# A two-layer attention and mixture-of-experts kernel: the router of the first feed-forward as a chain of its own

## The chip, the cores and the metric

One core of one Trainium2 chip runs the whole program. The metric is the device time of the kernel in microseconds (us). The kernel before took 1378.07 us, the median of three runs (1376.67 to 1379.87).

## What is computed

The input `x` has 16 sequences of 128 tokens with 256 features, 2048 tokens in all, and so has the context. Two layers follow each other; each is a mixing step and a feed-forward, each with a layer norm ahead and a residual sum behind. The mixing steps are long convolutions over the sequence, and the second feed-forward begins with attention. The first feed-forward is where the change is:

```python
logits = jnp.einsum('th,eh->te', x, gate_w)          # 16 experts
scores = jax.nn.softmax(logits, axis=-1)
topk_w, topk_idx = jax.lax.top_k(scores, K)          # K = 2
combine = jnp.sum(jax.nn.one_hot(topk_idx, E) * topk_w[..., None], axis=1)
gu = jnp.einsum('th,ehj->etj', x, w_gate_up)         # 256 -> 2 x 176 for each expert
h = _swiglu(gu, I)
y = jnp.einsum('eti,eih,te->th', h, w_down, combine)
gu_s = x @ shared_gate_up                            # 256 -> 2 x 352
y = y + _swiglu(gu_s, SI) @ shared_down              # the shared expert
```

Here `x` is normalized, `_swiglu` is `silu(first half) * second half`, and the result is added to the residual stream.

## The kernel before, in words

Five engines run programs of their own, each strictly in the order in which it is written, and wait for each other with semaphores. TensorE (`pe`) multiplies and transposes into eight banks of PSUM; VectorE (`dve`), ScalarE (`act`) and GpSimd (`pool`) work on the results; SyncE (`sp`) issues most transfers. There is no planner: the order of the lines is the order of the work.

The 16 blocks of 128 tokens are handled in four groups `g` of four blocks. For each group the first feed-forward does two things.

- The *router*. VectorE normalizes the four blocks into a buffer of rows `HR0` (`rows`), with the token's number behind the features. TensorE transposes them one by one into banks 6 and 7, alternating (L999), ScalarE copies each transpose to `hTa` (L771), and TensorE multiplies by the gate weights (L1006, the logits, bank 6). VectorE finds the largest two of 16 for each token (`picks`, L1399 to L1410), ScalarE makes the exponentials of the gates (L757), TensorE counts with two small products how many tokens of each expert stand ahead (`rank`, L980 and L981, bank 7), and VectorE makes each token's target row from it (`places`, L1419 to L1432). GpSimd then scatters the four blocks' rows, twice each, to a table in memory sorted by expert (L636, eight indirect transfers a group).
- The *shared expert*. `up(s, c)` multiplies chunk `c` of three (L1046) for all 512 tokens of group `s` into a pair of banks, ScalarE applies Silu (L765), VectorE multiplies by the second half into `aTg` (`gated`, L1457), `down(s)` multiplies back into banks 4 and 5 (L1034), and VectorE adds that to `X` (`sums`, L1464).

In the kernel before both are interleaved group by group: TensorE turns group `g`, makes its logits, does `down(g - 1)`, `up(g, 0)`, the rank of `g`, `up(g, 1)`, `up(g, 2)`, and goes to the next group. Behind the last rank, `count` (L1052) sums up the tokens of each expert, VectorE makes a table of tiles from it (`ends`, L1494 to L1516, and `tiles`), and TensorE turns two columns for it (L1058).

SyncE's queue holds, in this order: `stream_out0(0)` and `stream_out0(1)` (L439), which send the first two quarters of `X` out and wait for `dn_taken` of 2 and 4 (both halves of `sums(0)` and `sums(1)`); the padding rows of twelve experts (L116 to L120, which wait for the counts); and the loads of the expert loop (L459), which wait for all scatters and all padding. ScalarE issues the padding of the other four experts after its last Silu.

The expert loop `moe(0)` then goes over tiles of 128 sorted rows: load, transpose (L1071), up (L1079), transpose (L1088), down (L1115), and an indirect transfer that adds to the stream (L653). TensorE enters it after the last `sums`.

## Time and profile before

| | us |
|---|---|
| median of three runs | 1378.07 |
| lowest, highest | 1376.67, 1379.87 |
| the profiled execution | 1372.48 |
| its span | 1370.9 |
| TensorE busy | 1191.7 (87% of the span) |
| VectorE, GpSimd, ScalarE busy | 795.2, 689.1, 512.1 |
| mean granted clock of TensorE | 0.934 of full speed |

Times in the views are microseconds from the start of the span. PE is TensorE, DVE is VectorE, ACT is ScalarE, POOL is GpSimd; SPq is the queue of SyncE. A matmul of 32-bit numbers shows as two entries, so a chunk of `up`, four products of 512 columns, shows as eight. The granted clock is the share of TensorE's full clock: 1.00 is 2.4 GHz, 0.50 is 1.2 GHz. The code that the change touches runs from about 139 us to 240 us of the span.

### The profile page before, as it was taken

To read this page: it belongs to the slowest core of one execution; us is meant where nothing else is said; L and a number is where in the kernel's file an instruction comes from. 1 tells how busy PE (TensorE), PEld (TensorE's weight loads), DVE (VectorE), ACT (ScalarE), POOL (GpSimd) and SP (SyncE) were. 2 spreads that over 40 slices of the span, in tenths; PEclk is the share of its full clock that TensorE was granted. 3 is DMA by queue.
4 is the path that set the end of the run, shared out by engine and by line. 5 is a ranking of instruction groups with operands and counts; after the bars stand their busy time and mean duration, and the time that the engine had idled before them with its cause. 6 is when DMAs were issued, how large, how long until landed. Compare 5 with 4: busy or idle time off the path is not lost.

```text
span 1370.9 us, 25068 instructions
## 1 busy us (share of the span) xinstructions
PE 1191.7 (87%) x5472; PEld 729.6 (53%) x5473; DVE 795.2 (58%) x2868; ACT 512.1 (37%) x1765; POOL 689.1 (50%) x567
## 2 busy tenths in 40 slices
PE   4997897999549947999999999999998549999992
PEld 2443554666424433566666666666666325555551
DVE  5988544344368873767777777777765313333332
ACT  3000230333210001766666666666666113333330
POOL 5873233355446721545556665555666224544541
PEclk9999798899859977999999999999999669999996
DMA  8346023566673320000000000000000445555557
GB/s 271 109 132 228 33 81 119 106 99 99 133 244 115 96 61 10 1 5 21 20 20 20 20 20 20 20 20 20 20 22 33 151 111 86 90 87 88 87 88 210
DMA packets 100483, 110.27 MB, mean 80 GB/s; under 512 B 9312, under 2 KB 96224, under 8 KB 100192
## 3 DMA queue, kind: packets, MB, share of 16 engines
q1 hardware_dynamic: 77792, 79.54, 19.2%
q0 software_dynamic: 21216, 28.93, 12.7%
q10 hardware_dynamic: 1440, 1.40, 0.4%
q8 instruction: 14, 0.23, 0.1%
q14 instruction: 21, 0.17, 0.0%
HBM read 65.69 MB, written 48.34 MB: 83 GB/s over the span
## 4 chain that ended last, share of the span: by engine, by line
PE 82%; DMA 4%; DVE 4%; issue 4%; ACT 2%; SPq 2%; POOL 1%; POOLq 0%; DVEq 0%; ACTq 0%
PE PS L1079 14%; PE PS L1140 12%; PE PS L946 8%; PE PS L1196 8%; PE PS L1115 7%; PE PS L1185 5%; PE PS L1163 5%; PE PS L945 4%; PE PS L1173 4%; PE PS L1149 3%; PE PS L1046 3%; PE PS L1071 2%; PE PS L1088 2%; PE PS L1034 1%; DMA SCR<-stream 1%
## 5 line engine op out<-in xcount | busy, mean ns | idle before, releaser
L653 POOL DMA_INDIRECT stream<-SCR,row_tokens x114 | 177.1, 1553 | 206.3 <-ACT SCR L812 156.7
L1079 PE MATMUL PS<-WREG,SCR 128*128 x472 | 208.8, 565 | 8.2 <-issue 3.5
L825 ACT ACTIVATE SCR<-SCR 128x128 f32<-128x128 f32 x512 | 198.1, 391 | 2.8 <-DVE SCR L1622 2.8
L1140 PE MATMUL PS<-WREG,SCR 128*128 128x512 f32 x384 | 184.4, 612 | 0.5 <-ACT SCR L818 0.5
L692 POOL TENSOR_TENSOR SCR<-SCR 128x512 f32<-128x512 f32 x128 | 136.3, 1084 | 51.3 <-DVE SCR L1634 51.2
L636 POOL DMA_INDIRECT rows_by_expert<-SCR,POS x96 | 96.0, 1000 | 130.7 <-DVE POS L1432 97.3
L1555 DVE COPY SCR<-PS 128x256 f32<-128x256 f32 (+1 forms) x116 | 49.1, 423 | 175.9 <-PE PS L1088 173.0
L684 POOL TENSOR_TENSOR SCR<-SCR 128x512 f32<-128x512 f32 x64 | 81.4, 1273 | 91.3 <-DVE SCR L1606 91.1
L1079 PEld LDWEIGHTS PS<-WREG,SCR 128*128 128x128 f32 x472 | 81.4, 192 | 81.9 <-issue 65.3
L1622 DVE CUSTOM_DVE_ANT_0 SCR<-PS,SCR 128x128 f32<-128x128 f32 x512 | 112.9, 284 | 13.1 <-PE PS L1163 12.8
L1115 PE MATMUL PS<-WREG,SCR 128*128 (+1 forms) x456 | 117.4, 380 | 0.0
L1196 PE MATMUL PS<-WOR,SCR 128*128 128x256 f32 x512 | 117.1, 382 | 0.0
L1196 PEld LDWEIGHTS PS<-WOR,SCR 128*128 128x128 f32 x512 | 97.7, 191 | 27.6 <-issue 15.8
L1602 DVE TENSOR_TENSOR SCR<-PS,SCR 128x512 f32<-128x512 f32 x80 | 55.4, 692 | 83.9 <-PE PS L1140 83.7
L794 ACT ACTIVATE SCR<-PS 128x256 f32<-128x256 f32 (+1 forms) x118 | 42.4, 359 | 158.7 <-PE PS L1079 158.7
L1140 PEld LDWEIGHTS PS<-WREG,SCR 128*128 128x128 f32 x384 | 69.6, 198 | 59.2 <-issue 58.3
L825 ACT ACTIVATION_READ_ACCUMULATOR SCR<-SCR 128x1 f32 x512 | 97.3, 190 | 0.0
L946 PE MATMUL PS<-WREG,WOR 128*128 128x512 f32 x128 | 64.5, 607 | 28.7 <-POOL WREG L618 28.7
L1372 DVE TENSOR_TENSOR WOR<-PS,SCR 128x1024 f32<-128x1024 f32 x64 | 77.8, 1220 | 18.9 <-PE PS L946 16.4
L1115 PEld LDWEIGHTS PS<-WREG,SCR 128*128 128x128 f32 (+1 forms) x456 | 77.6, 190 | 6.0
L1629 DVE COPY SCR<-PS 128x512 f32<-128x512 f32 x64 | 44.1, 689 | 61.4 <-PE PS L1173 61.3
L618 POOL TENSOR_TENSOR SCR<-SCR 128x1024 f32 (+1 forms) x32 | 61.6, 1945 | 32.3 <-PE PS L946 29.8
(183 smaller groups left out, 2062.1 us busy)
## 6 DMA issues: line engine op xcount, KB each, us to landing
SCR<-rows_by_expert SPq DMA_DIRECT2D x120, 136.5 KB, 2.1
WREG<-in_w SPq DMA_DIRECT2D x32, 256.0 KB, 2.9
WREG<-in_gu SPq DMA_DIRECT2D x16, 352.0 KB
stream<-zrow SPq DMA_DIRECT2D x2, 2176.0 KB, 12.2
WOR<-toeplitz SPq DMA_DIRECT2D x32, 128.0 KB, 2.1
X<-stream SPq DMA_DIRECT2D x8, 512.0 KB, 7.0
SCR<-stream SPq DMA_DIRECT2D x8, 512.0 KB, 7.9
WREG<-in_w SPq DMA_DIRECT2D x2, 2048.0 KB, 11.8
```

The source lines that it names most:

```text
L636: g.indirect_dma_start(out=xs[n][:, :], out_offset=bass.IndirectOffsetOnAxis(ap=pos[:, j, k:k + 1], axis=0), in_=rows[:, j, :], in_offset= ...
L653: g.indirect_dma_start(out=acc[n][u][:, :], out_offset=bass.IndirectOffsetOnAxis(ap=ids[u][:], axis=0), in_=yt[u], in_offset=None, compute ...
L684: g.tensor_tensor(q, q, Bt[n % 2], ALU.add).then_inc(rp_ready, 1)
L692: g.tensor_tensor(s, s, rinv[i % 2][:, par, :].unsqueeze(2).to_broadcast([P, 4, P]), ALU.mult)\
L825: ins = a.activation(s, s, ACT.Exp, bias=nbias[i % 2][:, par, q:q + 1], scale=-1.0, accum_out=rs[i % 2][:, par, q:q + 1])
L946: ins = mm(bank, TZ[u][:, 0:P], kv[u % 2][blk][:, c], start=(blk == 0), stop=True)
L1079: ins = mm(PS[:, 2 + u, 0:2 * inter], xTt[u][:, k, :], up[:, k, ds(e, 1), :].rearrange("p e j -> p (e j)"), start=(k == 0), stop=(k == 1))
L1115: ins = mm(PS[:, 6 + u, 0:D], aTt[u][0:kr, k, :], down[:, k, ds(e[u], 1), :].rearrange("p e j -> p (e j)"), start=(k == 0), stop=(k == 1))
L1140: ins = mm(PS[:, 2 if c in (0, 4) else 3, :], hT[:, k, :], w[:, k, :], start=(k == 0), stop=(k == 1))
L1196: ins = mm(PS[:, 2, 0:D], OT[:, t, :], WO[:, t, :], start=(t == 0), stop=(t == 15))
L1372: v.tensor_tensor(weighted[blk].rearrange("p (b j i) -> p b j i", i=MD, j=MD), y, a, ALU.mult).then_inc(z_ready, 1)
L1622: ins = v.tensor_tensor_reduce(SM[i % 2][par][:, q, :], PS[:, par, q * P:(q + 1) * P], maskneg, -(HD ** -0.5), 3e38, ALU.add, ALU.min, nbi ...
```

## The change

The router of all four groups becomes a sequence that runs ahead, and the shared expert's chunks are put in between where the sequence would wait.

- TensorE's order is written out by hand: turn and logits of groups 0 and 1, then single chunks between ranks and turns of later groups, the count, and the rest of the shared expert. `down` is split in two halves that can stand apart.
- `HR0` has three buffers instead of two, `aTg` two instead of one, the logits two of their own (`LG0`).
- The logits are copied out of PSUM by ScalarE, not by VectorE, right behind the group's transposes.
- In `picks`, the four maxima are issued without waits between them, and then the four searches.
- VectorE and ScalarE have orders that match. `rows(3)` waits for the scatters of group 0 (it reuses buffer 0), and `places` of group 3 for those of group 1.
- SyncE and GpSimd have the same lists as before.

```diff
 
 
         hTa = carve(SCR, 4096, 2, NB * P)
-        HR0 = [carve(SCR, 8192 + 4 * XCOLS * u, 4, XCOLS) for u in range(2)]
+        HR0 = [carve(SCR, 8192 + 4 * XCOLS * u, 4, XCOLS) for u in range(3)]
         sgT = carve(WOR, 0, 3, 4 * P)
-        aTg = carve(WOR, 12 * P, 3, 4 * P)
+        aTg = [carve(WOR, 12 * P, 3, 4 * P), carve(SCR, 14848, 3, 4 * P)]
 
         R_AT = [16384, 17240]
 
...
                 r[name] = carve(SCR, at, *dims)
                 at += n
             return r
+        LG0 = [carve(SCR, 17080 + 64 * u, 4, E) for u in range(2)]
         RB = [route_bufs(R_AT[0], 4, 2), route_bufs(R_AT[1], 1, 4)]
         TI = [sb("TI0", [P, 4, 8], U32), sb("TI1", [P, 1, 8], U32)]
         POS0 = [sb(f"POS0{u}", [P, 4, 2], I32) for u in range(2)]
...
                     r = SCH[c]
                     a.activation(sgT[0:r, c, :], PS[0:r, 2 * ((3 * s + c) % 2), :], ACT.Silu).then_inc(sg_ready, 1)
 
-                for g in range(4):
+                def rows_t(g):
                     for j in range(4):
                         b = 4 * g + j
                         act.wait_ge(ht_full, b + 1)
                         a.copy(hTa[:, :, b * P:(b + 1) * P],
                                PS[:, 6 + j % 2, 0:D].rearrange("p (k s) -> p k s", k=2)).then_inc(ht_taken, 1)
-                    if g < 3:
-                        silu(g, 0)
-                    gate_exp(0, g)
-                    if g == 3:
-                        silu(g, 0)
-                    silu(g, 1)
-                    silu(g, 2)
+                    act.wait_ge(lg_full, g + 1)
+                    need(act, m_ready[0], g - 1)
+                    a.copy(LG0[g % 2], PS[:, 6, 0:64].rearrange("p (b e) -> p b e", e=E)).then_inc(lg_taken, 1)
+
+                rows_t(0)
+                rows_t(1)
+                gate_exp(0, 0)
+                silu(0, 0)
+                silu(0, 1)
+                rows_t(2)
+                gate_exp(0, 1)
+                silu(0, 2)
+                silu(1, 0)
+                silu(1, 1)
+                rows_t(3)
+                gate_exp(0, 2)
+                silu(1, 2)
+                silu(2, 0)
+                gate_exp(0, 3)
+                silu(2, 1)
+                silu(2, 2)
+                for c in range(3):
+                    silu(3, c)
 
             def moe(n):
                 m = ML[n]
...
                 pe.wait_ge(ws_in, 64)
 
 
-                for g in range(4):
+                def turn(g):
                     for j in range(4):
                         pe.wait_ge(h_ready[0], 4 * g + j + 1)
 
                         if j == 0:
                             need(pe, lg_taken, g)
                         elif j == 1:
-                            need(pe, rk_taken[0], g)
+                            need(pe, ht_taken, 4 * g)
+                            need(pe, rk_taken[0], g - 1)
                         else:
                             pe.wait_ge(ht_taken, 4 * g + j - 1)
                         for k in range(2):
-                            ins = tr(PS[:, 6 + j % 2, k * P:(k + 1) * P], HR0[g % 2][:, j, k * P:(k + 1) * P],
+                            ins = tr(PS[:, 6 + j % 2, k * P:(k + 1) * P], HR0[g % 3][:, j, k * P:(k + 1) * P],
                                      ident[:])
                         ins.then_inc(ht_full, 1)
                     pe.wait_ge(ht_taken, 4 * g + 4)
...
                             ins = mm(PS[:, 6, j * E:(j + 1) * E], hTa[:, k, b * P:(b + 1) * P], GT0[:, k, :],
                                      start=(k == 0), stop=(k == 1))
                     ins.then_inc(lg_full, 1)
-                    if g:
-                        down(g - 1)
-                    if g < 3:
-                        up(g, 0)
+
+                def rank4(g):
                     pe.wait_ge(m_ready[0], g + 1)
                     rank(0, 4, PS[:, 7, :], 64, rk_full)
-                    if g < 3:
-                        up(g, 1)
-                        up(g, 2)
-                up(3, 0)
+
+
+                turn(0)
+                turn(1)
+                up(0, 0)
+                rank4(0)
+                up(0, 1)
+                turn(2)
+                up(0, 2)
+                rank4(1)
+                up(1, 0)
+                up(1, 1)
+                turn(3)
+                down(0, 0)
+                rank4(2)
+                down(0, 1)
+                up(1, 2)
+                up(2, 0)
+                rank4(3)
+                up(2, 1)
                 pe.wait_ge(rk_taken[0], 4)
                 count(0)
-                up(3, 1)
+                up(2, 2)
                 tile_rows(0)
-                up(3, 2)
-                down(3)
-
-            def down(s):
+                down(1, 0)
+                down(1, 1)
+                for c in range(3):
+                    up(3, c)
+                for s in (2, 3):
+                    down(s, 0)
+                    down(s, 1)
+
+            def down(s, half):
 
                 pe.wait_ge(at_ready, 3 * s + 3)
-                for j in range(4):
+                for j in (2 * half, 2 * half + 1):
                     if j % 2 == 0:
                         need(pe, dn_taken, 2 * s - 1 + j // 2)
                     for c in range(3):
                         r = SCH[c]
                         ins = mm(PS[:, 4 + j // 2, (j % 2) * D:(j % 2 + 1) * D],
-                                 aTg[0:r, c, j * P:(j + 1) * P], SDN[0:r, c, :], start=(c == 0), stop=(c == 2))
+                                 aTg[s % 2][0:r, c, j * P:(j + 1) * P], SDN[0:r, c, :], start=(c == 0), stop=(c == 2))
                     if j % 2:
                         ins.then_inc(dn_full, 1)
 
...
                 ahead()
                 ln_roots(2 * n + 1, 4, NB)
 
-            def picks(n, nb, r):
+            def picks(n, nb, r, lg):
 
                 R, k = RB[n], TOPK[n]
+                settle(dve, dve_settled)
                 for j in range(nb):
-                    settle(dve, dve_settled)
-                    ch.link(v.max(R["TV"][:, j, :], R["LG"][:, j, :]))
-                    settle(dve, dve_settled)
-                    ch.link(v.max_index(TI[n][:, j, :], R["TV"][:, j, :], R["LG"][:, j, :]))
-                v.tensor_tensor(R["EX"], R["LG"], R["TV"][:, :, 0:1].to_broadcast([P, nb, E]),
+                    ins = v.max(R["TV"][:, j, :], lg[:, j, :])
+                ch.link(ins)
+                settle(dve, dve_settled)
+                for j in range(nb):
+                    ins = v.max_index(TI[n][:, j, :], R["TV"][:, j, :], lg[:, j, :])
+                ch.link(ins)
+                v.tensor_tensor(R["EX"], lg, R["TV"][:, :, 0:1].to_broadcast([P, nb, E]),
                                 ALU.subtract).then_inc(ex_in[n], 1)
                 ch.link(v.tensor_copy(R["TIF"], TI[n][:, :, 0:k]))
                 ch.link(v.tensor_tensor(
...
 
             def rows(g):
 
-                need(dve, scattered0[g % 2], g // 2 * (16 * 8))
-                H = HR0[g % 2]
+                if g == 3:
+                    dve.wait_ge(scattered0[0], 16 * 8)
+                H = HR0[g % 3]
                 for j in range(4):
                     b = 4 * g + j
                     v.tensor_copy(H[:, j, D + E:XCOLS].bitcast(I32), token_id[:, b:b + 1])
...
                     dve.wait_ge(up_full, 3 * s + c + 1)
                     dve.wait_ge(sg_ready, 3 * s + c + 1)
 
-                    need(dve, dn_full, 2 * s)
+                    need(dve, dn_full, 2 * s - 2)
                     r = SCH[c]
-                    v.tensor_tensor(aTg[0:r, c, :], sgT[0:r, c, :], PS[0:r, 2 * ((3 * s + c) % 2) + 1, :], ALU.mult)\
+                    v.tensor_tensor(aTg[s % 2][0:r, c, :], sgT[0:r, c, :], PS[0:r, 2 * ((3 * s + c) % 2) + 1, :], ALU.mult)\
                         .then_inc(at_ready, 1)
 
                 def sums(s):
...
                         v.tensor_tensor(xp, xp, PS[:, 4 + q, :], ALU.add).then_inc(dn_taken, 1)
 
                 dve.wait_ge(rstd_ready, 4)
-                for g in range(4):
-                    dve.wait_ge(lg_full, g + 1)
-                    v.tensor_copy(RB[0]["LG"], PS[:, 6, 0:64].rearrange("p (b e) -> p b e", e=E))\
-                        .then_inc(lg_taken, 1)
+
+                def picks4(g):
                     dve.wait_ge(lg_taken, g + 1)
-                    picks(0, 4, g)
-                    if g:
-                        sums(g - 1)
-                    if g < 3:
-                        gated(g, 0)
-                    places(0, 4, PS[:, 7, 0:64], g, HR0[g % 2], POS0[g % 2])
-                    if g < 3:
-                        rows(g + 1)
-                        gated(g, 1)
-                        gated(g, 2)
+                    picks(0, 4, g, LG0[g % 2])
+
+                def places4(g):
+                    if g == 3:
+                        dve.wait_ge(scattered0[1], 16 * 8)
+                    places(0, 4, PS[:, 7, 0:64], g, HR0[g % 3], POS0[g % 2])
+                rows(1)
+                picks4(0)
+                rows(2)
+                gated(0, 0)
+                places4(0)
+                picks4(1)
+                gated(0, 1)
+                places4(1)
+                gated(0, 2)
+                rows(3)
+                picks4(2)
+                gated(1, 0)
+                gated(1, 1)
+                places4(2)
+                sums(0)
+                gated(1, 2)
+                picks4(3)
+                gated(2, 0)
+                places4(3)
+                gated(2, 1)
                 ends(0)
-                gated(3, 0)
+                gated(2, 2)
                 tiles(0)
-                gated(3, 1)
-                gated(3, 2)
+                sums(1)
+                for c in range(3):
+                    gated(3, c)
+                sums(2)
                 sums(3)
 
             def ends(n):
```


## Rows read from the trace of the kernel before

**Rows 1.** Chain of waits, 120 to 250 us: start, us, what stood on the path.

```profile
142.81 3.60 PE PS L1006 x16
146.40 5.28 PE PS L1046 x8
...
161.46 1.96 PE PS L1006 x16
...
185.27 5.29 PE PS L1034 x24
190.56 3.43 PE PS L1046 x8
...
194.38 6.94 PE PS L1046 x16
...
218.58 0.07 SPq L117
...
233.41 3.29 DMA rows_by_expert<-zrow
...
241.32 2.71 PE PS L1079 x4
```

**Rows 2.** Timeline of TensorE: start, us, line, [idle before, what ended it].

```profile
139.98 1.09 PE L999 MATMUL PS<-ident,SCR 128*128 128x128 f32 x4 [8.39 <-DVE SCR L1441]
...
159.11 0.60 PE L999 MATMUL PS<-ident,SCR 128*128 128x128 f32 x4
...
227.52 5.46 PE L1034 MATMUL PS<-WREG,WOR 128*128 128x256 f32 x24 [1.46 <-DVE WOR L1457]
239.85 0.66 PE L1071 MATMUL PS<-ident,SCR 128*128 128x128 f32 x2 [6.88 <-DMA SCR<-rows_by_expert]
...
254.62 1.45 PE L1079 MATMUL PS<-WREG,SCR 128*128 x4
```

**Rows 3.** Timeline of VectorE, same columns.

```profile
139.38 0.14 DVE L1440 COPY SCR<-token_id 128x1 int32<-128x1 int32 x1
139.43 0.40 DVE L1441 TENSOR_SCALAR SCR<-X,lnv 128x256 f32<-128x256 f32 x1
...
146.92 0.18 DVE L1399 MAX8 SCR<-SCR 128x8 f32<-128x16 f32 x1 [0.16 <-DVE SCR L1469]
...
149.85 0.23 DVE L1402 TENSOR_TENSOR SCR<-SCR 128x64 f32<-128x64 f32 x1
...
150.84 0.80 DVE L1410 TENSOR_TENSOR mcum<-mcum,SCR 128x16 f32<-128x16 f32 x4
152.43 0.69 DVE L1457 TENSOR_TENSOR WOR<-WOR,PS 128x512 f32<-128x512 f32 x1 [0.79 <-ACT WOR L765]
...
214.71 0.22 DVE L1419 TENSOR_TENSOR SCR<-SCR 128x64 f32<-128x64 f32 x1
...
216.55 0.17 DVE L1432 CAST POS<-SCR 128x8 int32<-128x8 f32 x1
...
221.22 0.15 DVE L1513 TENSOR_SCALAR SCR<-SCR 128x1 f32<-128x1 f32 x1
```

**Rows 4.** Timeline of GpSimd: first and last of eight scatters of group 3.

```profile
217.57 0.96 POOL L636 DMA_INDIRECT rows_by_expert<-SCR,POS  x1 [8.50 <-DVE POS L1432]
...
226.42 0.96 POOL L636 DMA_INDIRECT rows_by_expert<-SCR,POS  x1 [0.30 <-issue]
```

**Rows 5.** DMA issues, 130 to 250 us: count, median us to landing.

```profile
rows_by_expert<-SCR,POS POOLq DMA_INDIRECT x32, 2.6
```

**Rows 6.** Timeline of SyncE: both transfers ahead of the padding.

```profile
171.14 20.83 SPq L439 DMA_DIRECT2D stream<-X  x2
```

**Rows 7.** Windows of TensorE: stretch, length, busy (entries), granted clock, DMA share, GB/s.

```profile
163.60:167.20 3.60, 3.60 (x11) 0.55 0.31 117
167.20:204.50 37.30, 35.18 (x136) 1.00 0.21 74
204.50:211.20 6.70, 6.70 (x21) 0.50 0.29 104
```

More of the change, by code:

```diff
@@ L698, in _ @@
             for g4 in range(4):
-                scatter(0, g4, 4, POS0[g4 % 2], HR0[g4 % 2], scattered0[g4 % 2], range(TOPK[0]))
+                scatter(0, g4, 4, POS0[g4 % 2], HR0[g4 % 3], scattered0[g4 % 2], range(TOPK[0]))
             moe(0)
@@ L1689, in body @@
                         dve.wait_ge(side_taken, side(b, 3))
-                        picks(1, 1, b - 2)
+                        picks(1, 1, b - 2, RB[1]["LG"])
                     if there(prev):
```

## The prediction

> **What bounds the kernel now.** I read the chain of waits first, then the timelines of the stage that the diff touches, then the SyncE queue's own waits, and last the granted clock by stretches. The diff touches only the first feed-forward's first half, from the first normalized rows (about 139 us into the span) to the first transpose of the expert loop at 239.85 us. Everything behind that is a queue of work that starts when the expert loop starts, so what the change is worth is how far that transpose moves, plus what the clock does around it.
>
> In the chain [rows 1] the reader sees two halves. From 142.81 to 217.8 the path runs through TensorE: logits, shared products (L1046, eight entries a chunk), down products (L1034). From 218.58 it leaves TensorE: the counts are known, SyncE issues its twelve padding DMAs one after the other, the last goes at 233.41 and takes 3.29 us, then the first tile is loaded. TensorE meanwhile finishes the shared expert at 232.98 (227.52 plus 5.46) and idles 6.88 us [rows 2]. So the routing chain ends last, 7 us behind TensorE, and the change pulls at that: it can gain those 7 us, less one addition, plus bubbles on TensorE, before TensorE itself is the end.
>
> **Prices.** A shared chunk costs 3.43 us at the high clock and 5.28 us where the clock rises inside it; a full down (24 entries) 5.29 us, so a half 2.65; logits 1.96 us, or 3.60 at the low clock [rows 1]. A turn of four blocks takes 2.35 us (159.11 to 161.46) or 2.83 (139.98 to 142.81) [rows 1, 2]. A rank costs about 0.4 (193.99, where the chunk at 190.56 ends, to the next one at 194.38 [rows 1]). On VectorE [rows 3] the four maxima and searches take 2.93 us (146.92 to 149.85), the rest of the picks 1.79 (to 151.64), places 2.0 (214.71 to 216.72), the rows of a group about 1.55 (four of the pairs that begin at 139.38), a gated product 0.69; it ends 1.45 us after its chunk (151.68 to 153.12), with ScalarE's Silu between.
>
> **The change, step by step.** I walk TensorE's new order; each step starts at the later of TensorE and what it waits for.
>
> *Start.* Logits 0 end at 146.40 as before. The copy of the logits moves from VectorE to ScalarE; a VectorE operation on as many columns takes 0.22 us (214.71 [rows 3]), and I take 0.3. Turn 1 now waits for it: turn 1 runs 146.9 to 149.7 and logits 1 at the low clock to 153.3. The first chunk starts there instead of at 146.40. I give it 5.28 us, as the first chunk of before needed: it ends at 158.6.
>
> *Group 0.* VectorE makes picks 0 by 150.1, then rows 2 into the third buffer. Places 0 now sit behind the first gated product: 160.05 to 162.0. The POOL engine's eight scatters start 0.85 us later (216.72 to 217.57) and are 1.265 us apart [rows 4], so the last is issued at 171.7 and has landed by 174.3 (2.6 us [rows 5]). TensorE: chunk (0,1) to 162.4, turn 2 to 164.75, logits 2 to 166.7, chunk (0,2) to 170.15, rank 1 to 170.5.
>
> *The added wait.* Rows 3 reuse the first buffer, so VectorE stops there for the scatters of group 0. It arrives at 172.35 and stands until 174.3; behind it are rows 3, picks 2 and two gated products. It costs nothing, because turn 3 is reached by TensorE only at 177.45 (chunks (1,0) and (1,1) in between) and wants the first row at 174.8; that cover is 2.7 us wide, and each microsecond by which scatters land beyond it goes on the path.
>
> *Groups 2 and 3.* Turn 3 to 179.8, logits 3 to 181.75, half a down, rank 2, half a down to 187.45, chunks (1,2) and (2,0) to 194.35. ScalarE loads its tables around each exponential as before; by my walk the gates of groups 1 and 2 are ready 1 to 2 us ahead of the rank that places wait for as well, those of group 3 when VectorE gets to them. A gate that came later would hold VectorE for as long as it is late, and only in group 3 is there no slack behind it. Rank 3 must wait for picks 3: these are behind gated product (1,2) at 192.4 and end at 195.7, a bubble of 1.4 us. Chunk (2,1) to 199.6, then the count. Before, SyncE's wait for the counts ended at 218.58 [rows 1], and the new count leads to 201.55 (it waits behind a gated product on VectorE): 17 us sooner.
>
> *Tail.* Chunk (2,2) to 203.2; the turn of the tile columns waits for VectorE's tables, which end 2.8 us after the counts (218.58 to 221.37 [rows 1, 3]), so at 204.35; the turn ends at 204.7. The two halves of down 1 end at 210.0, the three last chunks at 220.35, downs 2 and 3 at 230.95, the last sum at 231.75.
>
> *SyncE, which the diff doesn't touch, takes most of the 17 us away.* Its queue sends out the second quarter of X before it may issue any padding, and that waits for the second sum. Before, that transfer had gone by 191.97 (171.14 plus 20.83), long ahead of the count [rows 6]. Now it is behind down 1: 210.8. From the start of the padding to the transpose took 21.3 us (218.58 to 239.85 [rows 1, 2]); with 0.8 for the sum and 0.5 for the transfer issued ahead, the transpose comes 22.6 us after down 1, at 232.6. TensorE is free at 231.75, so both ends are nearly level. If only TensorE counted, 231.9; if the padding took its prior place ahead of that transfer, the same 231.9.
>
> *Picks without waits.* The four maxima are now issued one behind the other, and so are the searches. I took 1.5 us in place of 2.93. The bounds are 0.9 (each starting as soon as unchained neighbours do) and 2.93 (nothing gained). The nearest row is a 0.15 us copy at 139.38, behind which an independent operation starts at 139.43 [rows 3], so I stay near the low end.
> The Trainium skill's page "VectorE: DVE Perf Modes", section "The DRAIN you can't avoid", says the opposite: dropping semaphores between VectorE operations saves nothing, because each waits until the pipe is empty. For copies this short the row disagrees with it; by the rule picks 3 end 1.4 us later.
>
> *Clock.* The walk holds the high clock from 158.6 on. Before, two of the three later turns were followed by a fall to 1.2 GHz, 3.6 and 6.7 us long [rows 7], which cost 1.7 us (half of 3.6) and 3.35 us (half of 6.7); the third, at 181, was not (167.2 to 204.5 all high). The mean is 1.68. Two later turns remain (turn 1 is in the low stretch already), so I add 3.35 us. Bounds: 0 and 6.7. The transpose then comes at 236.0 (232.6 plus 3.35).
>
> *Start of the expert loop.* Before, TensorE stood 6.88 us and the loop's first products ran at the low clock: 2.71 us against 1.45 later [rows 2], two of them, and some four transposes at about 0.25 us extra each (less than half of the 0.66 at 239.85), 3.5 us in all. Now the standstill is 1.7 us. A pause of 1.46 us at 226 did not lower the clock, but the loop's start is full of pauses. Between 0 and 3.5 I take the middle, 1.75.
>
> **Sum.** 239.85 less 236.0 is 3.85; with 1.75 it is 5.6 us. The profiled execution took 1372.48 us (span 1370.9), so it would take 1366.9. The median of the runs, 1378.07, lies 5.6 us above it for reasons that its trace doesn't show; I subtract the same from it: **1372.5 us**. About 0.2% (2.76 us) can be told from no change.
>
> **Rivals.**
> 1. *High clock throughout.* No fall after turns 2 and 3 and a warm start of the loop: 7.2 plus 3.5 is 10.7 us, 1367.4. For it: the turn at 181 had no fall, and turns are now followed by dense chunks. Against: two of three fell. Chance 0.18.
> 2. *A fall after both turns, both long.* 3.35 us more: gain 2.25 with the middle start, 0.5 with a cold one, 1375.8 to 1377.6, no change. For it: the fall of 6.7 us [rows 7]; against: only one was as long. Chance 0.19.
> The Trainium skill's page "TensorE: Matmul & The Clock Gate", section "A second HAM failure mode: psum-queue depth-cycling", speaks for it: small idle spells between groups of matmuls are enough to send the clock back and forth. The trace agrees in two turns of three.
> 3. *Picks save nothing.* 1.4 us more: gain 4.2, 1373.9. Only the short copy speaks against it. Chance 0.10.
> That is the result of the VectorE page's rule above.
> 4. *Slower: the router runs at the low clock.* Turns, logits and lone chunks with waits between them now stand where dense products stood. The place is turn 1 to turn 3, the price is time at 1.2 GHz: each microsecond of it costs a half; against the walk's 232.6 it takes 20 us of additional low clock ahead of down 1 before the transpose passes 242.6, 2.8 us late: 1380.9. Against: apart from the start, the longest low stretch before was 6.7 us [rows 7], and the new order has dense chunks behind every turn but the first. Chance 0.11.
>
> **How the numbers follow.** The forecast (gain of 3 to 9 us, its own range 1369 to 1375) has 0.42. Faster by over 0.2% holds the forecast, rivals 1 and 3: 0.70. Within 0.2%: rival 2, 0.19. Slower: 0.11. The range leaves out rival 4 and the far half of rival 1: 1365.5 to 1378.5, which includes the spread of 1.6 us to either side that three runs showed.
>
> **What would show it.** In the trace after: the logits' copy on ScalarE; the count near 200 (earlier still at the high clock); SyncE's first padding straight behind the second transfer of X, not behind the count; the pause of TensorE ahead of the first tile's transpose below 3 us; VectorE standing 2 us ahead of rows 3; a low clock, if any, behind turns 2 and 3. The prediction is wrong if padding starts right after the count, if TensorE stands for VectorE more than 3 us at rank 3, if the scatters land later than 177, or if the gain is not in this stage.

## The result and the profile after

The changed kernel takes **1366.77 us** (median of four runs, 1364.16 to 1369.39); the kernel before, timed beside it, 1377.83 (1376.67 to 1379.87). The ratio is **0.9918 [0.9896, 0.9941]**: 11.1 us less, where 5.6 were forecast. The direction and the mechanism in the stage held; the size did not, by a factor of two. The time lies within the whole range of 1365.5 to 1378.5, but 2.2 us below the forecast's own range of 1369 to 1375: it lies in the part that was added for rival 1.

The same two kernels, timed twice more, gave 0.9931 [0.9907, 0.9954] (1377.54 to 1366.62) and 0.9930 [0.9904, 0.9956] (1376.78 to 1367.11).

The profiled execution of after took 1369.39 us (span 1367.8, mean granted clock 0.936), only 3.1 us less than the profiled one of before. I begin with this trace, step by step, and come back to why it shows so little.

Timeline of TensorE, after, from the first turn to the expert loop (start, us, engine, line, operation, tile, entries, [idle before, what ended it]):

```profile
139.07 1.09 PE L1017 MATMUL PS<-ident,SCR 128*128 128x128 f32 x4 [8.37 <-DVE SCR L1482]
...
148.64 3.60 PE L1024 MATMUL PS<-WREG,SCR 128*128 128x16 f32 x16 [0.46 <-ACT SCR L772]
152.08 5.50 PE L1083 MATMUL PS<-SCR,WREG 128*128 128x512 f32 x8
...
165.46 5.35 PE L1083 MATMUL PS<-SCR,WREG 128*96 128x512 f32 x8
...
182.12 4.52 PE L1071 MATMUL PS<-WREG,WOR 128*128 128x256 f32 x12
...
186.87 2.82 PE L1071 MATMUL PS<-WREG,WOR 128*128 128x256 f32 x12
...
197.84 0.44 PE L997 MATMUL PS<-SCR,tri 128*128 128x64 f32 x2 [1.29 <-DVE mcum L1450]
...
201.83 0.29 PE L1089 MATMUL PS<-mcum,ones 128*128 128x16 f32 x2
...
206.76 0.38 PE L1095 MATMUL PS<-ident,SCR 128*1 128x128 f32 x2 [1.14 <-DVE SCR L1570]
...
227.67 5.36 PE L1071 MATMUL PS<-WREG,SCR 128*128 128x256 f32 x24
234.73 0.41 PE L1108 MATMUL PS<-ident,SCR 128*128 128x128 f32 x2 [1.71 <-DMA SCR<-rows_by_expert]
...
239.06 2.71 PE L1116 MATMUL PS<-WREG,SCR 128*128 x4 [0.55 <-ACT SCR L806]
```

Against [rows 2], the pause ahead of the loop's first transpose has fallen from 6.88 to 1.71 us. The reader also sees what is still lost. A chunk of 5.35 us and a half down of 4.52, where others of the same size take 3.65 and 2.82, stand behind the two later turns: the granted clock was 0.50 from 166 to 168 us and from 184 to 186, so it fell there, as forecast. VectorE leaves a bubble of 1.29 ahead of the last rank and one of 1.14 ahead of the tile columns. Measured from the first turn, TensorE finishes the shared expert no sooner: 227.67 + 5.36 - 139.07 is 93.96 us, and before 227.52 + 5.46 - 139.98 is 93.0. So the stage's gain, 99.87 - 95.66 = 4.2 us, is the shorter pause (5.2) less 1.0 of longer work.

SyncE's queue in the same stretch (count of issues at the end):

```profile
190.44 23.05 SPq L440 DMA_DIRECT2D stream<-X  x2
215.13 13.35 SPq L120 DMA_DIRECT2D rows_by_expert<-zrow  x12
```

Before, its padding stood here:

```profile
219.97 13.77 SPq L120 DMA_DIRECT2D rows_by_expert<-zrow  x12
```

VectorE's step that reads the counts, in after:

```profile
203.52 0.16 DVE L1554 SCALAR_TENSOR_TENSOR tab<-cnt_s 1x8 int32<-1x8 f32 x1
```

And the chain of waits from `down(1)` on, up to the load that the first transpose waits for:

```profile
207.15 5.21 PE PS L1071 x24
212.38 0.70 DVE X L1505
213.09 0.39 SPq L440
...
228.14 3.45 DMA rows_by_expert<-zrow
231.73 0.28 SPq L459
232.48 2.12 DMA SCR<-rows_by_expert
```

VectorE has read the counts by 203.7 (L1554), nearly 15 us ahead of the 218.58 of [rows 1], yet the first padding goes at 215.13: the transfer of `X` in front of it, which in [rows 6] had gone by 191.97, now ends at 213.5, because it waits for the second sum (L1505). The first padding went at 219.97 before, so 4.8 of the 15 us arrive.

### Where the whole difference lies

One pair of traces can't carry a sum of 11 us. The before trace that the prediction used was 5.3 us under its kernel's median and the after trace 2.6 over its own. Both unchanged kernels were traced once more on one chip, at 1376.97 and 1366.95 us, each near its median. Lengths of segments, worked out from the starts of their first instructions:

| us | before, after (first pair) | difference | before, after (second pair) | difference |
|---|---|---|---|---|
| start to first turn | 139.98, 139.07 | 0.9 | 141.01, 140.57 | 0.4 |
| first turn to the loop's first transpose | 99.87, 95.66 | 4.2 | 101.46, 95.80 | 5.7 |
| from there to the first transfer of X back, behind the loop | 128.90, 130.06 | -1.2 | 130.67, 127.22 | 3.5 |
| rest | 1002.15, 1003.01 | -0.9 | 1002.26, 1001.71 | 0.6 |
| span | 1370.9, 1367.8 | 3.1 | 1375.4, 1365.3 | 10.1 |

The stage gains in both pairs. The expert loop loses 1.2 us in one and gains 3.5 in the other, and nearly all of that lies at its start: its first transfer that adds to the stream (L653, in after L654) came 13.67 us behind the first transpose in before and 14.99 in after in the first pair, 15.61 and 12.22 in the second. Windows of TensorE over the loop's first 14 us (stretch, length, busy and entries, granted clock, DMA share, GB/s), first pair, before and then after:

```profile
239.85:253.85 14.00, 11.86 (x38) 0.68 0.37 115
```

```profile
234.73:248.73 14.00, 11.31 (x30) 0.63 0.37 115
```

Second pair, before and then after:

```profile
242.47:256.47 14.00, 11.91 (x28) 0.51 0.37 115
```

```profile
236.37:250.37 14.00, 10.04 (x42) 1.00 0.41 125
```

In the second pair 28 entries stand against 42 in the same time. In the first pair the clock was lower in after (0.63) than in before (0.68). A third trace of after gave 1.00 again, with the segment at 127.22.

### The profile page after: what moved, and what is told of

It reads as the page before. It is cut to its first block, busy times and chain, and to the rows that moved or that the text cites. A ratio compares the mean times of both kernels' runs of the same rounds, so it can differ in the third digit from the quotient of the medians.

```text
span 1367.8 us, 25048 instructions
## 1 busy us (share of the span) xinstructions
PE 1192.3 (87%) x5472; PEld 731.3 (53%) x5473; DVE 790.8 (58%) x2864; ACT 510.0 (37%) x1767; POOL 688.7 (50%) x567
## 4 chain that ended last, share of the span: by engine, by line
PE 81%; DVE 4%; DMA 4%; issue 4%; ACT 2%; SPq 2%; POOL 1%; POOLq 0%; DVEq 0%; ACTq 0%
PE PS L1116 14%; PE PS L1177 12%; PE PS L963 8%; PE PS L1233 8%; PE PS L1152 7%; PE PS L1222 5%; PE PS L1200 5%; PE PS L962 4%; PE PS L1210 4%; PE PS L1186 3%; PE PS L1083 2%; PE PS L1108 2%; PE PS L1125 2%; DMA SCR<-stream 1%; PE PS L1071 1%
## 5 line engine op out<-in xcount | busy, mean ns | idle before, releaser
L654 POOL DMA_INDIRECT stream<-SCR,row_tokens x114 | 177.1, 1553 | 219.3 <-ACT SCR L829 123.7
L1409 DVE TENSOR_TENSOR WOR<-PS,SCR 128x1024 f32<-128x1024 f32 x64 | 77.6, 1218 | 16.8 <-PE PS L963 14.6
```

The source lines that it names most:

```text
L654: g.indirect_dma_start(out=acc[n][u][:, :], out_offset=bass.IndirectOffsetOnAxis(ap=ids[u][:], axis=0), in_=yt[u], in_offset=None, compute ...
L1409: v.tensor_tensor(weighted[blk].rearrange("p (b j i) -> p b j i", i=MD, j=MD), y, a, ALU.mult).then_inc(z_ready, 1)
```

## The experiments

Each was timed on one chip against the kernel before.

**The two kernels again.** Both unchanged, to measure the noise and to get traces nearer to the medians.

> The kernel before once more, unchanged, for a second trace of it. Theory 1 (the gain is only in the stage between the first rows and the first transpose of the expert loop, 4 to 6 us; what the runs show beyond that is the clock falling at other places from execution to execution): ratio 1.000 within 0.002; in the trace the stage, from the first turn to the first transpose of the expert loop, takes 97 to 105 us as in the first trace (99.9), and runs of one kernel differ by several us through granted clock elsewhere. Theory 2 (the stage of before is usually longer than the one trace showed, because low clock usually hits it harder): the stage takes 105 us or more in this trace, with more than 20 us of low clock in it.

> The changed kernel once more, unchanged, for a second trace of it and for a ratio with more runs. Theory 1: ratio 0.993 to 0.997 (4 to 9 us), the stage takes 93 to 97 us as in the first trace (95.7). Theory 2: ratio 0.990 to 0.993 (10 to 13 us).

Measured: before 1.000 [0.998, 1.002], so the ratio shows no bias; after 0.9931. The second pair of the table above is theirs. Before's stage is 1.6 us longer here than in its first trace, and nearly all of that is the pause (8.27 instead of 6.88): the last padding took 4.96 us to land, where it took 3.29 [rows 1]. The line of the chain, then TensorE's, in this trace of before:

```profile
234.40 4.96 DMA rows_by_expert<-zrow
```

```profile
242.47 0.66 PE L1071 MATMUL PS<-ident,SCR 128*128 128x128 f32 x2 [8.27 <-DMA SCR<-rows_by_expert]
```

The falls of the clock hit other downs (8.47, 7.12 and 5.44 us, against 7.12, 5.44 and 7.97), and TensorE's own end is level.

A third time on another chip:

> The changed kernel, unchanged, a third time, beside fresh runs of the kernel before. Theory 1 (4 to 6 us in the stage in every execution, 1.5 to 3.5 us more where the expert loop starts at the high clock): ratio 0.992 to 0.996, the stage 95 to 96.5 us. Theory 2 (the gain is 11 us in every execution): ratio 0.9915 to 0.9925.

Measured: 0.9930, stage 95.22. The changed order gave 95.2 to 95.8 in three traces, the old one 99.87 and 101.46.

**Picks with waits again.**

```diff
+                    settle(dve, dve_settled)
+                    ch.link(v.max(R["TV"][:, j, :], lg[:, j, :]))
+                    settle(dve, dve_settled)
+                    ch.link(v.max_index(TI[n][:, j, :], R["TV"][:, j, :], lg[:, j, :]))
```

> The changed kernel with the four maxima and searches again one behind the other with a wait after each, as before. Theory 1: picks take 2.9 us instead of 1.6; three of four groups have slack, so only picks of group 3 move the path: rank 3 starts 1.3 to 1.4 us later behind the last turn, time 1 to 2 us over the changed kernel (0.1%). Rival (VectorE is what paces the whole router): all four count, 5 us over the changed kernel.

Measured: 0.9950 [0.9934, 0.9966], median 3.1 us above after, more than I expected. VectorE, group 3, first in after, then with waits (same columns as before):

```profile
194.46 0.40 DVE L1436 MAX8 SCR<-SCR 128x8 f32<-128x16 f32 x4
...
195.51 0.17 DVE L1440 FIND_INDEX8 TI<-SCR 128x8 uint32<-128x16 f32 x1
195.59 0.07 DVE L1440 MATCH_VALUE_LOAD TI<-SCR 128x8 f32 x1
...
196.00 0.22 DVE L1442 TENSOR_TENSOR SCR<-SCR 128x64 f32<-128x64 f32 x1
```

```profile
195.96 0.17 DVE L1436 MAX8 SCR<-SCR 128x8 f32<-128x16 f32 x1
196.27 0.09 DVE L1438 MATCH_VALUE_LOAD TI<-SCR 128x8 f32 x1
...
198.70 0.22 DVE L1439 TENSOR_TENSOR SCR<-SCR 128x64 f32<-128x64 f32 x1
```

1.54 us against 2.74. TensorE with waits:

```profile
200.63 0.43 PE L997 MATMUL PS<-SCR,tri 128*128 128x64 f32 x2 [2.57 <-DVE mcum L1447]
...
201.12 5.35 PE L1083 MATMUL PS<-SCR,WREG 128*128 128x512 f32 x8
```

The bubble grows by 1.28, as it must, and then the next chunk takes 5.35 instead of 3.65: in this one trace the longer bubble was followed by a low clock that cost 1.7 more. The stage is 98.44, 2.6 longer than in after on that chip.

**Padding ahead of the second transfer of X.**

```diff
-            stream_out0(1)
 ...
-            moe(0, 12, lambda: (stream_out0(2), stream_out0(3)))
+            moe(0, 12, lambda: (stream_out0(1), stream_out0(2), stream_out0(3)))
```

> The changed kernel, with the second transfer of X moved behind the loads of the first two tiles in SyncE's queue, so that the padding starts when the counts are known. Theory 1 (both ends of the stage are nearly level): padding starts about 10 us earlier, at 204, and is done before TensorE is; the first transpose of the expert loop comes 0.7 to 1.2 us after the last sum's product at TensorE's own end, 1 to 1.5 us earlier than in the changed kernel, so the time falls by 1 us or not measurably. Rival (the SyncE queue is still what ends the stage): 5 us or more.

Measured: 0.9926 [0.9902, 0.9949], beside 0.9931 for after: nothing. SyncE's padding, then TensorE:

```profile
206.71 14.01 SPq L120 DMA_DIRECT2D rows_by_expert<-zrow  x12
```

```profile
229.35 5.36 PE L1070 MATMUL PS<-WREG,SCR 128*128 128x256 f32 x24
235.88 0.41 PE L1107 MATMUL PS<-ident,SCR 128*128 128x128 f32 x2 [1.17 <-DVE X L1504]
```

The padding goes out 10 us earlier than in the trace of after on that chip (216.75) and the pause ends on the last sum instead of the load, 1.17 instead of 1.71. Both ends are nearly level, as the walk had them.

**The count late.** In the changed kernel count and tables go behind the chunks of group 3, where they stood before.

```diff
-                count(0)
 ...
+                up(3, 0)
+                pe.wait_ge(rk_taken[0], 4)
+                count(0)
+                up(3, 1)
+                tile_rows(0)
```

> The changed kernel, with the count and the tables moved back behind chunk (3,0), some 12 us later. Theory 1 (SyncE's queue holds the padding until the second sum anyway, so most of the early count is given away): padding starts about 1 us later than in the changed kernel, the stage takes 96.5 to 97.5 us instead of 95.7, the time rises by about 1 us, hardly measurable. Rival (the early count is what the gain consists of): the stage is 10 us longer, 105 us, and the gain is gone.

Measured: 1366.55, after's time on the other chips (1366.62 to 1367.11); the ratio is 0.9952 [0.9931, 0.9973] because before took 1372.97 on that chip, where after itself was not run. The count runs at 216.45, the padding at 218.49, which is 76.8 us behind the first turn (76.2 in after), and the stage is 95.40. The early count, the plainest part of the change, is worth nothing by itself in this order of SyncE's queue: the padding does not start sooner for it.

**The old order with the last steps exchanged.** If the gain is that a `down` stands behind the count, moving it there in before should bring much of it. First with chunk (3,0) ahead:

```diff
-                    if g:
+                    if g in (1, 2):
 ...
+                down(2)
```

> The kernel before, with one thing moved: down 2 from ahead of the count to behind it, chunk (3,0) taking its place behind the last logits. No new buffers, old picks, old order of the router otherwise. Theory 1 (the gain of the stage is that about 6 us of TensorE's work stand behind the count instead of ahead of it, so the padding runs beside them): the count comes 4 to 5 us earlier, TensorE ends the shared expert 1 to 3 us later than before, the pause ahead of the loop shrinks from 7 or 8 us to 1 to 3, and the stage takes 95 to 97 us instead of 99.9 and 101.5: nearly the whole gain of the change in this stage. Rival (it takes the chain of all four groups with its buffers): 99 us or more.

Measured: 0.9983 [0.9966, 1.0000], stage 101.23. My expectation failed. ScalarE's queue, then the chain:

```profile
228.85 3.69 ACTq L120 DMA_DIRECT2D rows_by_expert<-zrow  x4
```

```profile
232.21 5.21 DMA rows_by_expert<-zrow
...
238.33 2.14 DMA SCR<-rows_by_expert
...
240.61 0.67 PE PS L1070 x2
```

SyncE began to pad at 216.97, 77.6 us behind the first turn, but ScalarE issues the padding of four experts behind its last Silu, and its last one landed at 237.4. The path had gone to the queue that I had not walked. In after ScalarE's four go out at 223.90, five microseconds sooner, because two downs stand behind the last chunk. So next `down(2)` was put behind the last chunk, with a second buffer for its activations:

```diff
-        aTg = carve(WOR, 12 * P, 3, 4 * P)
+        aTg = [carve(WOR, 12 * P, 3, 4 * P), carve(SCR, 14848, 3, 4 * P)]
 ...
+                down(2)
```

> The kernel before with down 2 behind the last chunk (3,2), so behind the count and behind ScalarE's last Silu too, and with the second activation buffer that this needs. Nothing else of the change. Theory 1, mended by the run in which only the count moved (two queues issue padding: SyncE's start at the count, ScalarE's at the last Silu; whichever lands last ends the stage, so TensorE's work has to stand behind both): the count comes 75 us after the first turn as there, ScalarE's four transfers go out about 84 to 85 us after it instead of 89.5, the padding has landed by 95, and the stage takes 96 to 98.5 us instead of 99.9 and 101.5. Rival (the later landing there had another cause, such as the transfers crowding each other): stage 100 us or more again.

Measured: ScalarE's padding at 226.00, stage 97.34, more than half of the way to after; but in time 0.9991 [0.9974, 1.0009], which can't be told from nothing. Its traced execution (1369.08 us) is the lowest of its twelve runs, whose median is 1373.96, so the trace doesn't speak for most of them. This one is inconclusive.

**TensorE kept busy in before's pause.** Six products that nobody reads, ahead of the expert loop.

```diff
+            def warm(n):
+                for _ in range(n):
+                    mm(PS[:, 0, :], ident[:], SGU[:, 0, 0:512], start=True, stop=True)
 ...
+            warm(6)
```

> The kernel before, with six products of 512 columns, read by nobody, in the pause of TensorE ahead of the expert loop (7 to 8 us). Nothing else moves. Theory 1 (part of the gain is that the loop no longer starts at the low clock): the stage up to the first transpose stays at 99 to 102 us, the first products of the loop take 1.45 us instead of 2.71, and the way from that transpose to the first transfer back of X takes 127 to 128 us instead of 128.9 and 130.7: 1.5 to 3 us less in all. Rival (the loop's start waits for its transfers, the clock is beside the point): 128.9 to 130.7 as before, time unchanged.

Measured: 0.9972 [0.9952, 0.9991], some 3.7 us. The pause is 1.11 us, the granted clock of the loop's first 14 us 0.76, and the segment behind the first transpose 127.73 instead of 128.90 or 130.67:

```profile
234.18 5.42 PE L1213 MATMUL PS<-WREG,ident 128*128 128x512 f32 x12 [0.78 <-DVE X L1469]
240.71 0.41 PE L1071 MATMUL PS<-ident,SCR 128*128 128x128 f32 x2 [1.11 <-DMA SCR<-rows_by_expert]
242.00 2.32 PE L1079 MATMUL PS<-WREG,SCR 128*128 x4 [0.89 <-ACT SCR L789]
```

The first transpose runs at 0.41 instead of 0.66, the product behind it is already slow again (2.32, where I had expected 1.45). So with nothing else of the change present, filling the pause was worth 0.1 to 0.5%, and the trace shows 1.2 to 2.9 us of that inside the loop. That the pause alone decides is not shown: the two variants above, with pauses of 6.24 and 5.16 us, had segments of 126.68 and 126.84.

**A chunk between the first turns.** Chunk (0,0) goes between turn 0 and turn 1, in ScalarE's order too.

```diff
-                turn(1)
                 up(0, 0)
+                turn(1)
```

> The changed kernel, with the first shared chunk between turn 0 and turn 1 instead of behind both. Theory 1 (two turns and two logits in a row keep TensorE at the low clock, and the logits there cost double): the chunk takes 5.3 us as it does now, but turn 1 and logits 1 run at the high clock, so chunk (0,1) starts 1.5 to 3 us earlier and the stage takes 93 to 94.5 us. Rival (the low stretch has the same length wherever the chunk stands): stage 95.7 us.

Measured: 0.9936 [0.9915, 0.9957], 1363.6 us, 3 us under the variant with the late count on the same chip (1366.55), which has after's time; stage 92.72.

```profile
145.87 5.58 PE L1083 MATMUL PS<-SCR,WREG 128*128 128x512 f32 x8
151.28 0.60 PE L1017 MATMUL PS<-ident,SCR 128*128 128x128 f32 x4
152.49 0.69 PE L1017 MATMUL PS<-ident,SCR 128*128 128x128 f32 x4 [0.60 <-ACT SCR L772]
153.64 1.96 PE L1024 MATMUL PS<-WREG,SCR 128*128 128x16 f32 x16 [0.46 <-ACT SCR L772]
```

The clock rises inside that chunk, and turn and logits of group 1 run high: logits 1.96 instead of 3.60. Two turns in a row at the low clock were a cost of the new order.

**Products ahead of the first turn.** Eight that nobody reads, in TensorE's idle time there.

```diff
+            warm(8)
```

> The changed kernel, with eight products of 512 columns, read by nobody, in the pause of 8 us that TensorE has ahead of the first turn. Theory 1 (the low clock at the start of the stage costs what its rows show): turns and logits of groups 0 and 1 and the first chunk run at the high clock, logits 1.96 instead of 3.60, chunk 3.43 instead of 5.3, so the first chunk ends 5 to 6 us earlier after the first turn; the stage takes 90 to 91.5 us and the time falls by 4 to 6 us against the changed kernel. Rival (the clock falls anyway in the turns, and VectorE's rows pace the start): stage 94 us or more.

Measured: 0.9946 [0.9926, 0.9966], 1365.83 us, not clearly below after; stage 92.73, where I had expected 90 to 91.5. The stage is as short as with the chunk between the turns, and the intervals of the two overlap.

```profile
130.92 7.03 PE L1250 MATMUL PS<-WREG,ident 128*128 128x512 f32 x16
139.46 0.73 PE L1017 MATMUL PS<-ident,SCR 128*128 128x128 f32 x4 [1.51 <-DVE SCR L1489]
...
141.62 2.84 PE L1024 MATMUL PS<-WREG,SCR 128*128 128x16 f32 x16 [0.46 <-ACT SCR L772]
...
147.62 3.60 PE L1024 MATMUL PS<-WREG,SCR 128*128 128x16 f32 x16 [0.46 <-ACT SCR L772]
151.06 6.20 PE L1083 MATMUL PS<-SCR,WREG 128*128 128x512 f32 x8
```

The first turn is fast, then the clock falls within the first logits (2.84) and stays low to the first chunk.

**What the runs pointed to, together.** The chunk between the turns, the padding first, chunk (2,1) ahead of the last rank and (2,2) ahead of the count (so that VectorE's two bubbles are covered), the tile columns behind `down(1)`, and the wait for the last sum behind the loop's first transposes. Of these only the chunk between the turns had gained time by itself; the padding first had brought nothing, and the others were not run alone.

```diff
-                rank4(3)
                 up(2, 1)
+                rank4(3)
+                up(2, 2)
 ...
+                if n == 0:
+                    pe.wait_ge(dn_taken, 8)
```

> The changed kernel with all that the runs pointed to: first chunk between turn 0 and turn 1, chunk (2,1) ahead of rank 3 and chunk (2,2) ahead of the count, the turn of the tile columns behind down 1, the padding ahead of the second transfer of X in SyncE's queue, and TensorE's wait for the last sum moved from ahead of the expert loop's first transpose to its first use of those banks. Theory 1 (TensorE's own work is what is left in this stage, and each of its bubbles counts): bubbles at rank 3 (1.3 us), at the tile columns (1.1) and ahead of the loop (1.2) go, the stage takes 89 to 91 us against 92.7 with the chunk between alone and 95.7 in the changed kernel; ratio 0.988 to 0.992. Rival (the padding or the scatters, now started at 206, become the end): 92 us or more.

Measured: **1361.96 us** (1359.19 to 1363.89), 0.9891 [0.9866, 0.9916], 5.2 us under after on the same chip. It beats both kernels. The stage is 88.51 and the pause is gone:

```profile
223.62 5.36 PE L1070 MATMUL PS<-WREG,SCR 128*128 128x256 f32 x24
228.81 0.40 PE L1107 MATMUL PS<-ident,SCR 128*128 128x128 f32 x2
```

Not all of that is gain, as the first transpose no longer waits for the last sum and the loop behind it took 130.11 us here. Against the trace of after on that chip the stage is 6.7 us shorter, and 3.8 of them are left at the first transfer of X back.

## Why the prediction was right, and where it was not

- *The bound.* Right: the routing chain ended last by the pause of 6.88 us, and the gain in the stage is what went of that pause (5.2) less 1.0 of longer work.
- *The walk.* Forecast 3.85 for the stage, measured 4.2 in the pair that it was made on. The start was 0.9 earlier, and the walk added its two falls (3.35) only at the end; with both in, its places (in brackets) are met to within half a microsecond: logits 1 end at 152.24 (152.4), the last rank starts at 197.84 (198.2), the counts at 203.7 (204.0), the tile columns at 206.76 (206.8), the second sum ends at 213.08 (213.3), the first transpose comes at 234.73 (235.1). The bubbles are 1.29 (1.4) and 1.14 (1.15).
- *SyncE takes the gain of the count away.* Right: with the count 12 us later the padding starts at the same place and the time is the same. And padding 10 us earlier brings nothing, because TensorE's end is level with it.
- *VectorE standing 2 us ahead of rows 3.* It stood 0.64 us; it arrived 0.6 later than in the walk and the scatters had landed 0.7 sooner. Off the path, as forecast. VectorE, after:

```profile
173.62 0.15 DVE L1481 COPY SCR<-token_id 128x1 int32<-128x1 int32 x1 [0.64 <-DMA rows_by_expert<-SCR,POS]
```

- *Picks.* Forecast 1.5, measured 1.27 (group 1) and 1.54 (group 3) in place of 2.93 [rows 3]; putting the waits back cost 3 us. Rival 3 fell. The rule of the Trainium skill behind it ("VectorE: DVE Perf Modes", "The DRAIN you can't avoid") doesn't hold for these: with waits each pair of a maximum and a search took 0.7 us, without them all four pairs took 1.54. The same page's section "Two Vector instructions with no wait between them" says that a held instruction starts only when every earlier one has finished, and the section on the drain itself excepts what is not held; the trace agrees with that, as the load at 195.59 starts ahead of the end of the search of 195.51 (0.17 long).
- *Two falls of the clock.* Forecast 3.35, measured 1.7 + 1.7 (5.35 against 3.65; 4.52 against 2.82). Rival 2 fell, and rival 4: neither fall was a long one. Rival 1 gave the time that came nearest (1367.4), but by luck: it needed no falls, and they came; of its two reasons only the warm start of the loop was seen, and not in every trace.
- *Start of the expert loop.* **This is the term that was mis-sized.** I took 1.75, the middle of 0 to 3.5. It measured 3.5 us in the second pair and -1.2, nothing, in the first. In two of three traces of after the clock stayed high over the loop's first 14 us, in neither of before; a pause of 1.71 us was followed by both. Over all nine traces of the new order and its variants the segment took 127.2 to 127.7 us in the five at a granted clock of 1.00, and 128.9 to 130.1 in the four at 0.63 to 0.88.
- *The basis.* The prediction subtracted the 5.6 us between the traced execution and the median unchanged, as something that the two kernels have in common. The second pair speaks against that: in the trace of before that lies near its median the stage is 1.6 longer, by a slower last padding. That adds 1.5 us to the stage's gain (5.7 instead of 4.2) and is the second part of the miss. With 3.5 for the loop and 1.0 that lies outside both, the second pair comes to 10.1; the last microsecond of the 11.1 stays open, and so does how often either of the two terms comes out this way, as there are only two traces of before. The size of the miss hangs on the runs too: on the chip where before took 1372.97, the variant with the late count was 6.4 us under it.

What stays open. The runs of the old order spread over 11 to 14 us on one chip, and their median differs by chip (1373.0 to 1377.8); those of after, of which there are a third as many, over 4 to 6, and their median stays at 1366.6 to 1367.1. In the traces of the new order the falls of the clock are the same each time, in the two unchanged ones of the old order other downs are hit each time; that this makes the spread was not shown. Nor can the loop's clock alone tell the length of its segment: two variants of before had it at 126.7 to 126.8 with a granted clock of 0.82 and 0.83. And the exchange of the last steps in the old order, with a stage of 97.34 in its trace, did not bring that in its median, so that the order of the last steps makes the gain of the stage is argued from the traces, not shown in time.

## What to carry to other kernels

Before pulling a step forward, write down every queue that its result has to pass; the count came 15 us sooner and its padding 5, and in the old order a second queue, ScalarE's, took over the path. Give a term that can come out at either end of its bounds as two cases, not as their mean. And read a second trace of the kernel before: where one execution lies 5 us from the median, find the stages in which it differs before you subtract the difference from both kernels.

## What the runs showed of the hardware

- A bubble of 2.57 us on TensorE in a dense stretch was followed by a low clock in one trace (the chunk behind it took 5.35 instead of 3.65); one of 1.29 at the same place was not. There 1.28 us more of waiting came with 1.7 us more of work.
- Dense work did not shield what followed it: 7 us of products stood ahead of the first turn, and the first logits and all of group 1 behind them fell to the low clock all the same (logits 2.84 and 3.60 against 1.96). One chunk between the two turns shortened the stage as much as the eight products ahead of both (92.72 and 92.73).
- The last padding on the path took 2.3 to 3.7 us to land in six traces (3.29 and 3.45 in the first pair) and 4.96 to 5.21 in three, all of the old order. What decides between them was not tested.
